# A fused vision-transformer layer with a mixture of experts: which of the first tiles take their rows by products, where TensorE runs empty products, and how two arrays of sums are used

### What is the reference?

```python
x = layernorm(h)                                    # no gain, no shift
logits = -sum((x[:, :, None, :] - keys) ** 2, -1) + x @ rw.T + rb      # 16 experts
topv, topi = top_k(logits, 4)
w = softmax(topv)
hidden = gelu(einsum('bld,efd->blef', x, w1) + b1)  # F = 1024
exp_out = einsum('blef,edf->bled', hidden, w2) + b2
fused = sum(w[..., None] * take_along_axis(exp_out, topi[..., None], axis=2), axis=2)
out = h + fused
```

### Which lines change?

- Two tiles (`MADE` = 2) take their rows by products in TensorE, from two 0/1 matrices `at32`; GpSimd builds the part of the two first row tiles. Their ScalarE copies to bf16 follow.
- `FIRST` is 5: tiles 2, 3 and 4 are gathered, and their row numbers come from one round of `select` behind `up(0)`. The round for tiles 1 and 2 ahead of `up(0)` is gone.
- TensorE's parts of the group (2) are placed otherwise, and empty products (`keep_warm`) stand before several of its waits: 15 in all.
- `place_rows` of the groups (2) and (3,4) is one pass on VectorE.
- The two arrays of sums are used for all tiles but the last five (`LAST`), then merged; the last five adds wait for one another.

```diff
 AT_LG = 0
 AT_POS = AT_LG + 2 * E
 GROUPS = [(0, 2), (2, 3), (3, 5)]
-FIRST = 4
+FIRST = 5
+MADE = 2
 SPLIT = 2 * RING
+LAST = 5
 ASK = 5
 NOBODY = 1024
 AT_SEL = 384
...
-        is_at = [bits(space[:, _o:_o + HALF]), bits(W_free[:, 2 * HALF:3 * HALF]), bits(W_free[:, 3 * HALF:4 * HALF]),
-                 bits(space[:, _o + HALF:_o + 2 * HALF])]
-        _o += 2 * HALF
...
                 subtract_max(t)
                 if 1 <= t < 4:
                     mask_heads(4 + t)
-                for t0, t1 in GROUPS:
-                    if t == last_attn(t1) + 2:
-                        inverse_std(3, t0, t1)
+                if t == last_attn(GROUPS[0][1]) + 2:
+                    inverse_std(3, *GROUPS[0])
+            pool.wait_ge(place_ready, GROUPS[0][1])
+            pool.wait_ge(places_set, 1)
+            pool.wait_ge(brow_ps, 1)
+            for i in range(MADE):
+                for t in range(2):
+                    o = G.tensor_scalar(at32[i][:, t, :], places[:, :], place_of[:, t, i:i + 1], None, ALU.is_equal)
+            o.then_inc(at32_pool, 1)
             pool.wait_ge(blank_out, 16)
-            scatter(pool, 0)
-            scatter(pool, 1, (0, 1))
+            scatter(pool, 0, (0,))
+            inverse_std(3, *GROUPS[1])
+            scatter(pool, 0, (1, 2, 3))
+            scatter(pool, 1, (0,))
             inverse_std(3, *GROUPS[2])
-            pool.wait_ge(place_ready, GROUPS[1][1])
-            pool.wait_ge(places_set, 1)
-            G.tensor_scalar(at0[:, 2, :], places[:, :], place_of[:, 2, 0:1], None, ALU.is_equal).then_inc(at0_pool, 1)
...
-            def take_rows(i, asked):
-
-                pool.wait_ge(id_ready, asked)
+            scatter(pool, 1, (1, 2, 3))
+
+            def take_rows(i):
+
+                pool.wait_ge(id_ready, 1)
                 pool.indirect_dma_start(
                     out=xg[:, i, 0:D], out_offset=None, in_=x_rows[:, :],
                     in_offset=bass.IndirectOffsetOnAxis(ap=who_id[:, i:i + 1], axis=0)).then_inc(found_in[i], 16)
 
-            scatter(pool, 2, (0,))
+            scatter(pool, 2)
+            scatter(pool, 3, (0,))
             pool.wait_ge(rows_out, 16 * ROW_TILES)
             pool.wait_ge(pads_out, 16)
-            take_rows(1, 1)
-            take_rows(2, 1)
-            scatter(pool, 2, (1, 2, 3))
-            scatter(pool, 3, (0, 1))
...
             scatter(pool, 4)
 
             pool.wait_ge(out_set, 16 * ROW_TILES)
             pool.wait_ge(out_blank, 16)
 
-            def add_rows(i, k):
-                to = who_id[:, k:k + 1] if isinstance(i, int) and i < FIRST else xg[:, k, AT_TOK:ROW_W].bitcast(u32)
-                odd = isinstance(i, int) and i % 2 == 1
+            def add_rows(k, to, sums, landed):
...
                     pool.sem_inc(retired, 1)
                 pool.wait_ge(y_ready, i + 1)
-                add_rows(i, i % RING)
-            for j in range(2):
-                pool.wait_ge(added[j], 16 * (SPLIT // 2))
-                pool.sem_inc(retired, 1)
-            pool.dma_start(out[0:TOK, :], odd_sum[0:TOK, :], accum_op=ALU.add, max_dma_last_dim=4608).then_inc(merged, 16)
-            pool.wait_ge(merged, 16)
+                add_rows(i % RING, who_id[:, i:i + 1] if i < FIRST else token(i % RING), (out, odd_sum)[i % 2], added[i % 2])
             pool.wait_ge(tables_ready, 1)
-            used = pool.value_load(used_i[0:1, 0:1], min_val=SURE_TILES, max_val=TILES)
+            early = pool.value_load(used_i[0:1, 1:2], min_val=SURE_TILES - LAST, max_val=TILES - LAST)
+            odd = pool.snap(early // 2)
+            even = pool.snap((early + 1) // 2)
             with pool.Fori(SPLIT // RING, (TILES + SLACK) // RING) as r:
                 for pair in range(0, RING, 2):
-                    with pool.If(r * RING + pair < used):
+                    with pool.If(r * RING + pair < early):
                         for k in range(pair, pair + 2):
-
-                            with pool.If(r * RING + k < used):
-                                pool.wait_ge(y_ready, r * RING + k + 1)
-                            with pool.If(r * RING + k < used):
-                                add_rows(r * RING + k, k)
-                                pool.wait_ge(added[0], 16 * (r * RING + k + 1 - SPLIT // 2))
+                            i = r * RING + k
+                            with pool.If(i < early):
+                                pool.wait_ge(added[k % 2], 16 * (r * (RING // 2) + k // 2))
                                 pool.sem_inc(retired, 1)
+                                pool.wait_ge(y_ready, i + 1)
+                            with pool.If(i < early):
+                                add_rows(k, token(k), (out, odd_sum)[k % 2], added[k % 2])
+            pool.wait_ge(added[0], even * 16)
+            pool.wait_ge(added[1], odd * 16)
+            pool.sem_inc(retired, 2)
+            pool.dma_start(out[0:TOK, :], odd_sum[0:TOK, :], accum_op=ALU.add, max_dma_last_dim=4608).then_inc(last_added, 16)
+            for j in range(LAST):
+                i = pool.snap(early + j)
+                place = pool.snap(i - i // RING * RING)
+                pool.wait_ge(last_added, 16 * (j + 1))
+                pool.wait_ge(y_ready, i + 1)
+                for k in range(RING):
+                    with pool.If(place == k):
+                        add_rows(k, token(k), out, last_added)
+            pool.wait_ge(last_added, 16 * (LAST + 1))
...
             store_rows(*GROUPS[2])
             exp_w(*GROUPS[2])
             A.activation(warm[:, 1:2], warm[:, 1:2], ACT.Gelu)
-            act.wait_ge(xgT_ps, 1)
-            for c in range(DCH):
-                o = A.copy(xgT[:, 0, c, :], ps[:, 1 + 4 * c, 0:P])
-            o.then_inc(xgT_ready, 1)
-            act.wait_ge(at0_ready, 2)
-            act.wait_ge(at0_pool, 1)
-            A.copy(is_at[0][:, :, :], at0[:, :, :]).then_inc(at0_copied, 1)
+            for i in range(MADE):
+                act.wait_ge(xgT_ps, i + 1)
+                for c in range(DCH):
+                    o = A.copy(xgT[:, i, c, :], ps[:, made_bank(i, c), 0:P])
+                o.then_inc(xgT_ready, 1)
+            for i in range(MADE):
+                act.wait_ge(at32_pool, 1)
...
                     out=place_of[:, t0:t1, :],
                     in0=ps[:, route_bank(t0), AT_POS:AT_POS + n * E].rearrange("p (t e) -> p t e", e=E)[:, :, 0:FIRST],
                     scalar=1.0, in1=M[:, t0:t1, 0:FIRST], op0=ALU.add, op1=ALU.mult).then_inc(place_ready, n)
-                if t0 == 0:
-                    dve.wait_ge(brow_ps, 1)
-                    dve.wait_ge(gw_act, 1)
-                    find_rows(0, 0, 2).then_inc(at0_ready, 1)
-                    find_rows(1, 0, 2)
-                    find_rows(2, 0, 2)
-
-            def place_rows(t0, t1):
-
-                n = t1 - t0
+
+            def place_rows(first, last):
+
+                t0, t1 = first[0], last[1]
+                for a, b in ((first, last) if first != last else (first,)):
+                    V.tensor_tensor(slot[:, a:b, :], ps[:, route_bank(a), AT_POS:AT_POS + (b - a) * E].rearrange("p (t e) -> p t e", e=E),
+                                    K("base")[:, None, :].broadcast_to([P, b - a, E]), ALU.add).then_inc(pos_read, b - a)
+                dve.wait_ge(pos_read, t1)
                 ts = slice(t0, t1)
-                V.tensor_tensor(slot[:, ts, :], ps[:, route_bank(t0), AT_POS:AT_POS + n * E].rearrange("p (t e) -> p t e", e=E),
...
+                    residual(*GROUPS[0])
+                    shift_logits(*GROUPS[0])
+                if t == last_attn(GROUPS[0][1]) + 2:
+                    choose(*GROUPS[0])
+                    normal(*GROUPS[0])
+                if t == last_attn(GROUPS[0][1]) + 3:
+                    place(*GROUPS[0])
+                    place_rows(GROUPS[0], GROUPS[0])
+                if t == last_attn(GROUPS[1][1]) + 1:
+                    residual(*GROUPS[1])
+                    shift_logits(*GROUPS[1])
+                if t == last_attn(GROUPS[1][1]) + 2:
+                    choose(*GROUPS[1])
+                    normal(*GROUPS[1])
 
             scores(0)
             scores(1)
...
             place(*GROUPS[1])
+            for i in range(MADE):
+                o = find_rows(i, 2, 3)
+            o.then_inc(at32_ready, 1)
             choose(*GROUPS[2])
             normal(*GROUPS[2])
             place(*GROUPS[2])
-            find_rows(0, 3, 5).then_inc(at0_ready, 1)
-            find_rows(1, 2, 5).then_inc(at_ready, 1)
-            find_rows(2, 2, 5).then_inc(at_ready, 1)
-            place_rows(*GROUPS[1])
-            dve.wait_ge(sel_ps, 1)
-            name_rows(slice(1, 3), ps[:, 6, AT_SEL:AT_SEL + 4].rearrange("p (i n) -> p i n", n=2))
-            name_ids(slice(1, 3), 1)
-            find_rows(3, 0, 5).then_inc(at_ready, 1)
-            place_rows(*GROUPS[2])
+            for i in range(MADE):
+                find_rows(i, 3, ROW_TILES).then_inc(at32_ready, 1)
```

(141 more changed lines are left out.)

20 lines of the change are left out of this document (11 added, 9 removed).

### Where does the old version spend its time?

The page is one execution under the profiler, slowest core; times in us unless marked ns, Lnnn a source line. Parts: engine busy times, 40 slices in busy tenths (PEclk is TensorE's granted clock), DMA queues, the critical chain, the costliest instruction groups (busy, mean ns, idle before and its releaser), DMA issues.

```text
span 298.2 us, 6264 instructions
## 1 busy us (share of the span) xinstructions
PE 273.3 (92%) x2060; PEld 247.6 (83%) x2060; DVE 119.2 (40%) x379; ACT 92.4 (31%) x282; POOL 105.9 (36%) x118
## 2 busy tenths in 40 slices
PE   8998879999777999999999999999999999999920
PEld 8886768777656899999999999999999999999910
DVE  4899784668866654112222222222222222222200
ACT  3005424554411313333333333333333333333300
POOL 4278924924175577322222222210222222223230
PEclk9999999999975599999999999999999999999985
DMA  6975999999999676899999999999769999872120
GB/s 237 397 236 185 292 301 280 284 341 387 388 402 400 216 224 245 229 333 375 375 376 371 375 374 374 375 372 323 272 157 358 276 315 337 262 237 28 25 23 13
DMA packets 50868, 84.74 MB, mean 284 GB/s; under 512 B 3200, under 2 KB 22464, under 8 KB 50720
## 3 DMA queue, kind: packets, MB, share of 16 engines
q1 hardware_dynamic: 45120, 76.64, 75.0%
q0 software_dynamic: 4784, 6.71, 11.4%
q10 hardware_dynamic: 944, 1.13, 1.1%
HBM read 65.73 MB, written 19.33 MB: 285 GB/s over the span
## 4 chain that ended last, share of the span: by engine, by line
PE 34%; DMA 32%; issue 17%; DVE 7%; POOL 3%; POOLq 1%; ACT 1%; SPq 1%; DVEq 0%; ACTq 0%
DMA out<-space 23%; PE ps L1460 8%; PE ps L1473 7%; DMA space<-in_x_tok 3%; DMA out<-odd_sum 3%; DMA odd_sum<-space 3%; PE ps L1234 2%; PE ps L1244 2%; PE ps L1280 2%; PE ps L1305 2%; PE ps L1406 2%; PE ps L1328 2%; PE ps L1293 2%; POOL out L572 2%; DVE stats L784 1%
## 5 line engine op out<-in xcount | busy, mean ns | idle before, releaser
L1460 PEld LDWEIGHTS ps<-space,wslots 128*128 128x128 f32 x544 | 65.6, 198 | 0.9
L1460 PE MATMUL ps<-space,wslots 128*128 128x128 f32 x544 | 65.9, 281 | 0.0
L744 ACT ACTIVATE space<-ps,wslots 128x128 f32<-128x128 f32 x136 | 38.9, 369 | 85.7 <-PE ps L1460 85.7
L1473 PE MATMUL ps<-wslots,space 128*128 128x256 f32 x272 | 61.5, 379 | 0.0
L572 POOL DMA_INDIRECT out<-space x17 | 26.4, 1554 | 91.2 <-issue 68.5
L1473 PEld LDWEIGHTS ps<-wslots,space 128*128 128x128 f32 x272 | 50.4, 190 | 6.1
L1091 DVE COPY space<-ps 128x256 f32<-128x256 f32 x24 | 10.2, 425 | 72.1 <-PE ps L1449 72.1
L744 ACT ACTIVATE space<-ps,kspace 128x128 f32<-128x128 f32 x64 | 18.3, 368 | 39.7 <-PE ps L1460 39.7
L1460 PEld LDWEIGHTS ps<-space,kspace 128*128 128x128 f32 x256 | 29.8, 192 | 0.4
L1460 PE MATMUL ps<-space,kspace 128*128 128x128 f32 x256 | 29.9, 275 | 0.0
L1473 PE MATMUL ps<-kspace,space 128*128 128x256 f32 x128 | 29.0, 379 | 0.0
(11 more groups left out here) (174 smaller groups left out, 316.6 us busy)
## 6 DMA issues: line engine op xcount, KB each, us to landing
wslots<-in_w1exp SPq DMA_DIRECT2D x17, 1028.0 KB, 11.1
wslots<-in_w2exp SPq DMA_DIRECT2D x17, 1024.0 KB, 13.2
x_sorted<-blank SPq DMA_DIRECT2D x1, 10600.0 KB, 41.0
kspace<-in_w1exp SPq DMA_DIRECT2D x8, 1028.0 KB, 10.6
kspace<-in_w2exp SPq DMA_DIRECT2D x8, 1024.0 KB, 13.4
space<-x_sorted SPq DMA_DIRECT2D x21, 132.5 KB, 10.6
vspace<-in_b SPq DMA_DIRECT2D x1, 2048.0 KB, 11.9
space<-in_x_dim SPq DMA_DIRECT2D x5, 384.0 KB, 8.7
```

What stands on the lines that cost most here:

```text
L744: o = A.activation(hid[:, k % 2, fc, :], ps[:, 2 * (k % 2) + half, f * P:(f + 1) * P], ACT.Gelu, bias=wslot(k)[:, b1_at(fc):b1_at(fc) + 1])
L1460: o = mm(ps[:, 2 * (k % 2) + half, f * P:(f + 1) * P], wslot(k)[:, w1_at(c, fc):w1_at(c, fc) + P], xgT[:, k % 2, c, :], start=(c == 0), st ...
L1473: o = mm(ps[:, 5 + k % 2, 0:D], hid[:, k % 2, fc, :], wslot(k)[:, W1_COLS + fc * D:W1_COLS + (fc + 1) * D], start=(fc == 0), stop=(fc == F ...
```

### How fast was the old version?

| | before |
|---|---|
| median of 3 runs | 300.29 us (299.82 to 300.5) |
| profiled execution | 300.23 us |
| its span | 298.2 us |
| mean granted TensorE clock | 0.955 of full |
| PE busy, whole span | 273.3 us (92%) |
| DVE, ACT, POOL busy | 119.2, 92.4, 105.9 us |
| chain that ended last, by engine | PE 34%, DMA 32%, issue 17% |
| of it the accumulating adds (`out<-space`) | 23% |
| merge of `odd_sum` into `out`, in the chain | 200.10 us, 8.32 us long |
| DMA | 84.74 MB, mean 284 GB/s |

### What was expected?

Two sequences were taken as the bound: TensorE's gapless work from first `up` to last `down`, and the adds waiting for one another. Head 4 to 5.5 us plus tail 2.2 us, together 6 to 8 us, gave 293.5 us (290.5 to 297.5).

### Faster or slower?

Change in run time: -2.9%.

The kernel after took 292.31 us in the median of four executions (291.01 to 293.32), beside 300.19 us for the kernel before (299.82 to 300.5): a ratio of 0.9709, with a 95% interval of 0.9668 to 0.975. It is faster, by 7.9 us between the medians, and lies inside the range that was given.

A forecast was written before the change was run, and what follows sets the result against it.

The forecast's parts named there:

- The first `up` would lose no clock: Head: if empty products hold the clock through the short waits before, the first `up`, 6.12 us before, gives 2.4 us.
- forecast 1.5 us: Head: the projection, 3.65 us for eight instructions before, gives about 1.5 us if the clock is held.
- Sixteen row products in about 2.9 us: Head: eight more row products on the path; 16 at full clock take about what eight took before, 2.9 us.
- a wait for VectorE's comparisons behind the first `up`: Behind the first `up`: a short wait for three larger comparisons, costing about 1 us together with more selects there.
- The longer round of selects: Behind the first `up`: more selects there, costing about 1 us together with a short wait for VectorE's comparisons.
- The head gives 4 to 5.5 us: Sum of the gains and costs at the kernel's head, up to the first `down`: 4 to 5.5 us.
- 0.7 and 0.3 us: Head: gains from dropping the round of selects ahead of `up` (0.7 us) and the transpose of tile 1 (0.3 us).
- The adds give 2.2 us: Tail: with two arrays until the merge, the last add starts about 0.5 us behind its result instead of 2.7 us.
- Five serial adds fit beneath five tiles: Behind the merge: five adds of 5.3 us just fit beneath five tiles of 7.3 us, if the merge isn't late.
- The way to the other side: Clock falls anyway, 16 row products take about 6 us, merge and serial adds end later: about 302 us; slower 0.06.
- whatever starts TensorE's sequence earlier ends it earlier: From first `up` to last `down` TensorE has no idle time, so an earlier start means an earlier end.

### Why was the prediction right, and where its terms were off?

The prediction was 293.5 us with a range of 290.5 to 297.5 us; 292.31 us was measured. The main cause of the outcome is twofold. TensorE starts the experts some 5 us sooner (first `down` at 102.44 instead of 107.61 us), above all since the projection and the first `up` run at the full clock; and the accumulating adds no longer set the end, worth 3.6 us by themselves (1.73 us of lag behind the last result and 1.88 us behind the last add). That the forecast came so near is in part luck: in the profiled execution the head delivered 3.39 us where 4 to 5.5 us were forecast, and the adds 3.61 us where 2.2 us were. The changed head alone, with the old adds, took 296.0 us (ratio 0.9801, 0.9708 to 0.9894); the changed adds alone, with the old head, took 296.18 us (ratio 0.9839, 0.9776 to 0.9903); the product of the two ratios is 0.9643, and the whole change measured 0.9709 (0.9668 to 0.975) and 0.966 (0.9598 to 0.9721) in a second series.

- **The first `up` would lose no clock: 2.4 us. Right.** It went from 6.12 to 3.84 us, the projection from 3.65 to 1.97 us (forecast 1.5 us), with a granted clock of 1.00 from 75 to 100 us where it had been 0.50 from 95 to 100 us. That the empty products are needed for it was shown by removing them: without them the kernel took 296.49 us and with them 291.72 us on one chip, at mean clocks of 0.958 to 0.966 and 0.981 to 0.992, the first `up` took 6.31 us, and the first `down` started at 107.61 us. They aren't enough alone: put into the kernel before, they held the clock in the first `up` (3.81 us) but not in the projection (3.18 us), and that kernel took 299.99 us (ratio 0.9951, 0.9915 to 0.9986). The projection's part belongs as much to the moved work: without any empty product it took 1.96 us in one profile of the kernel after and 3.75 us in another. The Trainium skill (TensorE: Matmul & The Clock Gate, Part 1) says that activity is what releases the throttle; the two traces agree, in that 15 products without a use, 4.4 us of work in six places, saved 4.8 us; the fall in the first `down`, described below, came although TensorE was busy, and doesn't fit it.
- **Sixteen row products in about 2.9 us, and a wait for VectorE's comparisons behind the first `up`. Nearly.** The products took 3.37 us. The wait didn't come: the comparisons ended at 98.84 us, and the selects began at 100.33 us, right behind that `up`. The longer round of selects and this wait were to cost about 1 us; from the end of the first `up` to the first `down` it is 1.95 us, and was 1.93 us with the transpose in it.
- **The head gives 4 to 5.5 us. Right as to the start, not as to what arrives.** The first `down` starts 5.17 us sooner. The terms that were given (2.4, 1.5, 0.7 and 0.3 us, less about 1 us) come to 3.9 us only; left out was that the projection starts 0.98 us sooner (82.90 instead of 83.88 us), and the charge of 1 us was too high. Of the 5.17 us not all arrives: in the profiled execution TensorE's last result comes only 3.39 us sooner. The step that failed is that the clock, once held up to the first `up`, would stay up behind it, where no loss was counted: it fell to 0.50 in the first `down`, which took 5.41 instead of 3.62 us. The fall doesn't come in each execution: a second profile of the same kernel has 3.72 us for that `down`, no fall, and a span of 289.3 us. An empty product behind each of the five selects ahead of it didn't prevent the fall (5.34 us) and cost 1.2 us.
- **The adds give 2.2 us, as the last one would start 0.5 us behind its result. Too small, for a term that was left out.** The last add starts 0.95 us behind the end of its result (282.10 to 283.05 us) and the lag shrank by 1.73 us. Not forecast was the stretch behind the last add, which went from 10.03 to 8.15 us. With GpSimd's loop one empty turn shorter the kernel before had 9.2 us there: the tests of tiles that aren't in use ran behind the last landing, 0.8 us a turn. In the new order the loop ends before the merge, where its time is hidden.
- **Five serial adds fit beneath five tiles. Right, with little room.** They came 5.4 to 5.6 us apart, up to 5.9 us in a second profile of the same kernel, and the last was released by VectorE in each of the profiles with the new adds, always 1.43 or 1.44 us behind the start of the result.
- **The way to the other side (302 us: the clock falls all the same, 16 row products take 6 us, and the merge with five serial adds ends later). It didn't come, and its price was too high.** Without the empty products the clock does fall. In the second series' profile of that kernel the 24 and 16 row products took 5.47 and 4.04 us, and the last add started at 288.23 us, where the kernel before has 288.17 us; the kernel took 298.39 us there, beside a median of 301.9 us for the kernel before, as the end behind the last add is shorter (8.27 instead of 10.03 us).

The prediction said that whatever starts TensorE's sequence earlier ends it earlier, and added what the adds give. The addition holds, but with the old adds the head's gain reaches the end by the start of their chain, and not by the end of TensorE's work. In the kernel before the 13 adds behind the merge each wait for the landing of the one before. The first of them, at 210.63 us, starts 12.3 us behind the start of its result and the last 3.16 us behind; they come 6.5 us apart on average and 5.1 us over the last four, while the results come 7.2 us apart. So the adds catch up but never wait for a result, and they set the end while TensorE is 92% busy. With the new head and the old adds the merge came 5.3 us sooner, the chain started 5.2 us sooner, and the last add 4.67 us sooner. The Trainium skill (DMA: Bandwidth & Descriptors, Rules for kernel authors) says that nothing holds the bytes between the reading and the writing of an accumulating DMA, so that another on the same bytes has to wait for its semaphore; no run here left that wait out. Two arrays let two adds be under way, and with 20 tiles in them instead of 12 the adds keep up with the results: the last one before the merge, at 247.03 us, starts 1.41 us behind the start of its result.

### What carries over to other kernels?

Where TensorE waits a few times for up to a microsecond each ahead of a dense stretch, products without a use in those waits can pay: here 4.4 us of them gave back 4.8 us. In the old order of work, in which TensorE still stood 1.8 us in one place, the same products gave 1.5 us. Before crediting TensorE's gain to the end, follow the chain behind it: a chain of transfers that wait for one another can set the end while TensorE is 92% busy. TensorE's gain then counts by how much sooner that chain starts, and the differences in the chain's length (77.1 to 79.6 us in four profiles) are larger than a small gain. Close loops over a largest possible count before the last transfer, not behind it.

### What was not expected of the hardware?

- TensorE's granted clock fell to 0.50 while the engine had been busy without a gap for ten microseconds (93.35 to 103 us), at 1.00 until then, and rose again about 3.5 us later. What lowers it there stays open: a product of 128 columns behind each of the narrow ones before it didn't prevent it. The fall comes in some executions of the same kernel and not in others: 0.981 and 0.992 are the lowest and highest mean clocks in five executions of it on one chip, and of its two profiles one has the fall in the first `down` and one hasn't.
- An accumulating add of the same size is issued 4.8 to 8.8 us behind the one before, where each waits for the last: 4.8 to 5.6 us from 263 us on, when little else moves (26 GB/s from 270 to 280 us in the kernel before), and up to 8.77 us (246.83 to 255.60 us) while weights are loaded (272 GB/s from 250 to 260 us).
- One turn of GpSimd's loop in which no tile is in use took 0.8 us.
